# Five shared PSUM banks, a second MLP layer in two steps, and a shorter first guess of the inverse root, in a two-layer transformer

**Profile.** The page is one execution under the profiler, slowest core; times in us unless marked ns, Lnnn a source line. Parts: engine busy times, 40 slices in busy tenths (PEclk is TensorE's granted clock), DMA queues, the critical chain, the costliest instruction groups (busy, mean ns, idle before and its releaser), DMA issues.

```text
span 324.3 us, 7219 instructions
## 1 busy us (share of the span) xinstructions
PE 297.7 (92%) x2458; PEld 250.5 (77%) x2458; DVE 221.0 (68%) x535; ACT 205.8 (63%) x698; POOL 155.5 (48%) x289
## 2 busy tenths in 40 slices
PE   6999789899879889977998999999999999999986
PEld 6979567668757667756787787889878988898975
DVE  4864996799885797799768567774748863661431
ACT  3553799999987797885899845448654535531210
POOL 3728885778947725895423453642246231320000
PEclk9596987999999999999999999999999999999999
DMA  6997622020000100000000100000000000000000
GB/s 184 250 299 246 217 83 80 32 68 3 0 2 0 68 0 3 3 1 2 0 2 14 55 0 2 0 17 2 18 1 2 0 18 16 3 0 19 16 2 32
DMA packets 14035, 14.28 MB, mean 44 GB/s; under 512 B 1568, under 2 KB 12960, under 8 KB 14000
## 3 DMA queue, kind: packets, MB, share of 16 engines
q1 hardware_dynamic: 14000, 13.83, 14.0%
HBM read 12.76 MB, written 1.06 MB: 43 GB/s over the span
## 4 chain that ended last, share of the span: by engine, by line
PE 64%; DVE 18%; POOL 8%; issue 5%; ACT 2%; DMA 1%; SPq 1%; DVEq 0%; POOLq 0%; ACTq 0%
PE ps_linear L1572 16%; PE ps_hidden L1376 6%; PE ps_hidden L1378 6%; PE ps_hidden L1377 6%; PE ps_probs L1507 5%; DVE z L1264 3%; PE ps_linear L1542 3%; PE ps_output L1523 3%; DVE neg_max L1275 3%; PE ps_scores L1496 2%; PE ps_hidden L1396 2%; PE ps_scores L1406 2%; PE ps_linear L1376 2%; PE ps_scores L1491 2%; PE ps_turn L1412 2%
## 5 line engine op out<-in xcount | busy, mean ns | idle before, releaser
L986 ACT ACTIVATE z<-z,neg_max 128x128 f32<-128x128 f32 x128 | 49.6, 395 | 4.0 <-DVE neg_max L1275 4.0
L826 POOL TENSOR_TENSOR h_lo<-xn,h_hi 128x256 fp32r<-128x256 f32 x32 | 25.0, 783 | 36.7 <-ACT h_hi L950 36.6
L1006 ACT ACTIVATE probsT<-ps_probs 128x512 f32<-128x512 f32 x48 | 28.4, 591 | 16.9 <-PE ps_probs L1507 14.5
L1507 PE MATMUL ps_probs<-ident,z 128*128 128x128 f32 x192 | 30.9, 285 | 3.7 <-ACT probsT L1006 2.3
L1042 ACT ACTIVATE g_a<-ps_hidden 128x256 f32<-128x256 f32 x32 | 12.4, 386 | 32.1 <-PE ps_hidden L1378 31.0
L1572 PE MATMUL ps_linear<-WdT,g_h 128*128 128x256 f32 x128 | 29.4, 383 | 1.3 <-DVE g_h L1347 1.3
L1572 PE MATMUL ps_linear<-Wfc2T,g_h 128*128 128x256 f32 x128 | 29.3, 382 | 1.3 <-DVE g_h L1334 0.8
L880 POOL TENSOR_TENSOR z<-z,row_inv 128x512 f32<-128x512 f32 x16 | 17.1, 1067 | 27.8 <-DVE row_inv L1289 27.7
L1507 PEld LDWEIGHTS ps_probs<-ident,z 128*128 128x128 f32 x192 | 21.6, 142 | 8.0 <-ACT probsT L1006 3.4
L1572 PEld LDWEIGHTS ps_linear<-Wfc2T,g_h 128*128 128x128 f32 x128 | 23.7, 190 | 4.9 <-issue 1.1
L1572 PEld LDWEIGHTS ps_linear<-WdT,g_h 128*128 128x128 f32 x128 | 23.7, 190 | 4.8 <-issue 1.4
(11 more groups left out here) (171 smaller groups left out, 910.7 us busy)
## 6 DMA issues: line engine op xcount, KB each, us to landing
gamma<-gamma_scratch SPq DMA_DIRECT2D x8, 256.0 KB, 3.5
stage<-in_Wada SPq DMA_DIRECT2D x6, 256.0 KB, 4.9
X<-in_x SPq DMA_DIRECT2D x4, 256.0 KB, 3.8
stage<-in_Wqkv SPq DMA_DIRECT2D x4, 256.0 KB, 5.6
Wfc2T<-in_Wfc SPq DMA_DIRECT2D x1, 1024.0 KB, 7.1
stage<-in_Wfc SPq DMA_DIRECT2D x4, 256.0 KB, 3.6
WdT<-in_Wd SPq DMA_DIRECT2D x1, 1024.0 KB, 8.0
stage<-in_Wg SPq DMA_DIRECT2D x4, 256.0 KB, 2.6
```

What stands on the lines that cost most here:

```text
L826: pool.tensor_tensor(h_lo[:, m, :, j * P:(j + 1) * P], h_full[:, m, j, :, :], h_hi[:, m, :, j * P:(j + 1) * P].bitcast(F32), ALU.subtract) ...
L986: ins = act.activation(z[:, d, u, :], z[:, d, u, :], ACT.Exp, bias=neg_max[:, d, u:u + 1], accum_out=head_sum[:, n % 2, t, u, b:b + 1])
L1006: act.activation(probsT[:, G % 2, :, :], bank_of(key)[:, :].rearrange("p (u q) -> p u q", u=4), ACT.Copy).then_inc(is_freed(key)[0], 1)
L1507: ins = pe.transpose(bank[:, u * P:(u + 1) * P], z[:, G % DEEP, u, :], ident[:, :])
```

**Starting point.**

| what | before |
|---|---|
| time, median of 3 | 325.62 us |
| time of the profiled execution | 326.22 us |
| its span | 324.3 us |
| TensorE matmul busy | 297.7 us (92%) |
| VectorE (DVE) busy | 221.0 us (68%) |
| ScalarE (ACT) busy | 205.8 us (63%) |
| GpSimd (POOL) busy | 155.5 us (48%) |
| granted TensorE clock, mean | 0.968 |

**Reference program.**

```python
# layer 0; gamma, scale, shift come from silu(cond) @ Wada.T + bada
qkv = (ln(x) * (scale1 + 1) + shift1) @ Wqkv.T + bias
qn = q / max(norm(q), 1e-12) * sm;  kn = k / max(norm(k), 1e-12)
x = x + (softmax(qn @ kn.T + bias) @ v @ Wproj.T + bproj) * gamma1
h = gelu_tanh((ln(x) * (scale2 + 1) + shift2) @ Wfc1.T + bfc1)
x = x + (h @ Wfc2.T + bfc2) * gamma2
# layer 1
h = rms(x) * w * (1 + t @ tw.T)
x = x + softmax(rope(h @ Wq.T) @ rope(h @ Wk.T).T / sqrt(32)) @ (h @ Wv.T) @ Wo.T
h = rms(x) * w2 * (1 + t @ tw2.T)
x = x + (silu(h @ Wg.T) * (h @ Wu.T)) @ Wd.T
```

**Patch.** Turns, linear products, hidden tiles, turned probabilities, modulations and the second MLP layer take their banks from one pool of five. The second MLP layer is two steps of four inner tiles into one bank; the first waits for half of the gates, the second for all. The first guess of the inverse root is one DVE operation on the integer view instead of two. Two additions on POOL are written with a second operation, a multiplication by 1.0. The priorities are other numbers, and three assumed durations differ, so that the order of the steps and the bank of each differ too.

```diff
-BANK_KINDS = {"turn": ["turn"], "linear": ["linear"], "hidden": ["hidden0", "hidden1"],
-              "scores": ["scores"], "probs": ["probs"], "output": ["output"]}
+BANK_KINDS = {"shared": ["shared0", "shared1", "shared2", "shared3", "shared4"], "scores": ["scores"],
+              "output": ["output"]}
...
-        down_before = [("down", 2 * r - 1)] if r else []
+        down_before = [("down_end", 2 * r - 1)] if r else []
...
+        half_done = ("gelu" if layer == 0 else "gate", r, chunks // 2 - 1)
...
-            add(("down", n), "PE", 3.45, [done, ("load_whole", "Wfc2" if layer == 0 else "Wd"),
-                                        prev(("down",), n)], "linear", at=a)
-            add(("residual", "m", n), "DVE", 0.335, [("down", n), prev(("residual", "m"), n)]
+            add(("down", n), "PE", 1.73, [half_done, ("load_whole", "Wfc2" if layer == 0 else "Wd"),
+                                        prev(("down_end",), n)], "shared", at=a)
+            add(("down_end", n), "PE", 1.73, [done, ("down", n)], at=a)
+            add(("residual", "m", n), "DVE", 0.335, [("down_end", n), prev(("residual", "m"), n)]
...
-                pool.tensor_scalar(msq[:, k, 1:2], spread, LN_EPS, None, ALU.add).then_inc(rstd_mid[kind], 1)
+                pool.tensor_scalar(msq[:, k, 1:2], spread, LN_EPS, 1.0, ALU.add, ALU.mult).then_inc(rstd_mid[kind], 1)
...
-                pool.tensor_scalar(t, t, 1.875, None, ALU.add).then_inc(qk_root_step, 1)
+                pool.tensor_scalar(t, t, 1.875, 1.0, ALU.add, ALU.mult).then_inc(qk_root_step, 1)
...
-                dve.tensor_scalar(qk_t[:, j, :].bitcast(I32), qk_fl[:, j, :].bitcast(I32), 1, None,
-                                  ALU.logical_shift_right).then_inc(qk_halved, 1)
-                dve.wait_ge(qk_halved, o + 1)
-                dve.tensor_scalar(qk_r[:, j, :].bitcast(I32), qk_t[:, j, :].bitcast(I32), -1, ROOT_MAGIC, ALU.mult,
-                                  ALU.add).then_inc(qk_guess, 1)
+                dve.tensor_scalar(qk_r[:, j, :].bitcast(I32), qk_fl[:, j, :].bitcast(I32), -0.5, float(ROOT_MAGIC),
+                                  ALU.mult, ALU.add).then_inc(qk_guess, 1)
...
+            def down_tiles(n, tiles):
+                j, (b, _) = n % 2, PLAN[("down", n)]
+                name = "Wfc2" if layer_of(n) == 0 else "Wd"
+                for f in tiles:
+                    ins = pe.matmul(psum[b][:, 0:C], g_h[:, f, j * P:(j + 1) * P], WT1[name][:, f, :],
+                                    start=(f == 0), stop=(f == FT - 1))
+                return ins
...
             def down(n):
+                r, chunks = n // 2, FT // 2 if layer_of(n) == 0 else FT
+                take(("down", n))
+                pe.wait_ge(whole_loaded["Wfc2" if layer_of(n) == 0 else "Wd"], 16)
+                pe.wait_ge(g_ready, mlp_ord(r, chunks // 2 - 1) + 1)
+                down_tiles(n, range(FT // 2))
+
+            def down_end(n):
+                pe.wait_ge(g_ready, mlp_ord(n // 2 + 1, 0))
+                down_tiles(n, range(FT // 2, FT)).then_inc(filled[PLAN[("down", n)][0]], 1)
```

More of the change, by code:

```diff
@@ L82 @@
 SLOT, START, DUE_US = 0.0, 0.0, 0.0
-GROUP_US = [-6.5, -554.0]
-ATT_BASE = [-3890.5, -875.0, -147.0, -2073.0, 1326.5, -859.0, 551.0, 1266.0]
-MLP_BASE = [374.5, 2507.0, -998.5, -79.5, -1090.5, -2655.5, 3581.0, -1914.5]
+GROUP_US = [41.5, -871.5]
+ATT_BASE = [-4247.0, -1474.0, -480.5, -362.5, 1970.0, -2902.0, 13.0, 1115.0]
+MLP_BASE = [936.0, 5182.0, -1432.5, 1460.0, -2095.0, -3629.5, 3064.0, -4297.5]
 CHUNK_SHIFT = {
-    'Wfc1': 3051.0, 'Wg': 4947.0, 'Wkv': -232.0, 'Wq': 8011.0, 'Wqkv': 3139.5, 'Wu': -4501.0, 'ada': 1911.5,
-    'tw1': -2373.0, 'tw2': -367.0}
@@ L89 @@
-MLP_SPAN = [-1198.5, 1936.5]
+    'Wfc1': 1663.0, 'Wg': 11043.0, 'Wkv': -1865.5, 'Wq': 782.0, 'Wqkv': -310.0, 'Wu': -1596.0, 'ada':
+    3982.5, 'tw1': 1231.5, 'tw2': -4119.5}
+MLP_SPAN = [-1756.5, 2372.0]
 SHIFT = {
[L91 to L106, removed]
[3 rows of a table removed]
@@ new lines @@
+    'warm': 900.0, 'angles': -1785.5, 'attn_copy': -566.0, 'cond_silu': 4005.5, 'cond_tanh': -395.0, 'down':
+    770.0, 'exp': 3735.5, 'fc1': -4224.5, 'gamma_load': -2986.5, 'gamma_store': 1961.0, 'gate': 3029.5,
+    'gate_up': 1851.0, 'gelu': -3066.5, 'gelu_in': 2697.0, 'gelu_inner': 2248.0, 'head_clip': -1686.0,
+    'head_exp': 655.0, 'inv_copy': 1344.0, 'inv_spread': -1301.5, 'inv_turn': -2113.0, 'k_copy': 68.5,
+    'k_turn': 327.0, 'load': -2382.0, 'load_small': -1346.5, 'load_whole': 1867.0, 'load_x': -2503.0,
@@ new lines @@
+    'mask_add': -2144.0, 'modulate': 4963.5, 'modulated': -4323.0, 'norm_apply': -5841.0, 'norm_high':
+    -671.5, 'norm_low': 1191.5, 'norm_mod': 2162.0, 'norm_probs': -2225.5, 'norm_root': 7947.5,
+    'norm_stats': -5086.0, 'norm_turn': 1435.5, 'probs_copy': -1808.0, 'probs_turn': -1225.5, 'project':
+    1603.5, 'q_copy': -1030.5, 'q_turn': 1731.5, 'qk1_copy': 4688.0, 'qk1_turn': -7024.5, 'qk_copy':
+    -1153.0, 'qk_high': -2530.0, 'qk_low': -2547.0, 'qk_product': -6425.5, 'qk_root': 3086.0, 'qk_scale':
@@ new lines @@
+    -723.5, 'qk_square': -4428.0, 'qk_sum': 2208.5, 'qkv1_copy': -2082.5, 'qkv1_product': 4324.0,
+    'residual': -2880.0, 'residual_add': 1342.5, 'rope': 2200.0, 'row_inverse': 2943.5, 'row_max': -3435.0,
+    'scores': -273.5, 'sines': 3987.0, 'store': 5841.0, 'sum_inverse': -4514.0, 'tanh': 1781.0, 'v_copy':
+    -4408.5, 'v_product': -1038.0, 'values': -622.5, 'weight_high': -716.5, 'weight_low': 1438.0,
+    ('norm_stats', 'a'): -309.5, ('norm_stats', 'm'): -492.0, ('norm_root', 'a'): -591.5, ('norm_root',
@@ L112, in CHUNK_DUE @@
+    'm'): -1937.0, ('norm_apply', 'a'): -3225.5, ('norm_apply', 'm'): -1217.0, ('norm_turn', 'a'): -3185.5,
+    ('norm_turn', 'm'): -994.5, ('norm_mod', 'a'): -876.5, ('norm_mod', 'm'): -2069.0, ('norm_high', 'a'):
+    610.5, ('norm_high', 'm'): -1885.0, ('norm_low', 'a'): -506.5, ('norm_low', 'm'): 1107.0, ('residual',
+    'a'): 1476.0, ('residual', 'm'): -2311.0, ('residual_add', 'a'): 2771.5, ('residual_add', 'm'): 461.0,
+    'down_end': 2566.5}
 def CHUNK_DUE(c):
@@ L117 @@
 MOD_OF = {("ada", 2): 0, ("ada", 4): 1, ("ada", 3): 2, ("ada", 5): 3, ("tw1", 0): 4, ("tw2", 0): 5}
-BANK_KINDS = {"turn": ["turn"], "linear": ["linear"], "hidden": ["hidden0", "hidden1"],
-              "scores": ["scores"], "probs": ["probs"], "output": ["output"]}
+BANK_KINDS = {"shared": ["shared0", "shared1", "shared2", "shared3", "shared4"], "scores": ["scores"],
+              "output": ["output"]}
 BANKS = [b for kind in BANK_KINDS.values() for b in kind]
+KIND_OF = {b: kind for kind, banks in BANK_KINDS.items() for b in banks}
 CLOCK_WINDOW = 3.413
@@ L184, in list_steps @@
             add(("modulate", c), "PE", 0.9, [("load", c), ("cond_silu",)]
-                + [("modulate", q) for q in IS_ADA if IS_ADA[q] == IS_ADA[c] - 1], "hidden", at=due)
+                + [("modulate", q) for q in IS_ADA if IS_ADA[q] == IS_ADA[c] - 1], "shared", at=due)
             add(("modulated", c), "DVE", 0.3, [("modulate", c)] + ([("load_small",)] if CHUNKS[c][1] < 2 else []),
@@ L222, in norm @@
             add(("norm_turn", kind, n), "PE", 0.29, [("norm_apply", kind, n), prev(("norm_turn", kind), n)]
-                + [("modulated", c) for c in mods], "turn", at=a)
+                + [("modulated", c) for c in mods], "shared", at=a)
             add(("norm_mod", kind, n), "ACT", 0.7 if layer == 0 else 0.51, [("norm_turn", kind, n), prev(("norm_mod", kind), n)], frees=("norm_turn", kind, n), at=a)
@@ L243, in list_steps @@
                 w_ready = ("weight_low", CHUNK_AT[("Wqkv", 2)])
-                add(("qk_product", n), "PE", 1.55, [("norm_low", "a", n), w_ready, last_j.get(("qk", j))], "linear", at=a)
+                add(("qk_product", n), "PE", 1.55, [("norm_low", "a", n), w_ready, last_j.get(("qk", j))], "shared", at=a)
                 add(("qk_copy", n), "DVE", 0.6, [("qk_product", n), ("load_small",), last_j.get(("qk", j))], frees=("qk_product", n),
@@ L247, in list_steps @@
                 add(("qk_square", n), "ACT", 0.5, [("qk_copy", n), last_j.get(("pack", j))], at=a)
-                add(("v_product", n), "PE", 0.8, [("norm_low", "a", n), ("qk_product", n), ("weight_low", LAST_CHUNK["Wqkv"]), last_values], "linear", at=a + 0.1)
+                add(("v_product", n), "PE", 0.8, [("norm_low", "a", n), ("qk_product", n), ("weight_low", LAST_CHUNK["Wqkv"]), last_values], "shared", at=a + 0.1)
                 add(("v_copy", n), "DVE", 0.4, [("v_product", n), last_values],
                     frees=("v_product", n), at=a)
-                add(("qk_sum", n), "DVE", 1.3, [("qk_square", n), ("head_exp",), last_j.get(("qk", j))], at=a)
-                add(("qk_root", n), "Pool", 3.5, [("qk_sum", n)], at=a)
-                add(("qk_scale", n), "DVE", 1.0, [("qk_root", n)], at=a)
+                add(("qk_sum", n), "DVE", 1.17, [("qk_square", n), ("head_exp",), last_j.get(("qk", j))], at=a)
```

(32 more changed lines are left out.)

**Predicted.** The prediction took TensorE to bound the kernel, with slack in idle time and filler. Its terms, 3.5 + 2.5 + 0.5 = 6.5 us off 325.62, gave 319.1 us, range 312.5 to 324.5.

**After the run.** Faster: a run takes 4.4% less time than it did.

The changed kernel takes 309.65 us (median of 4 runs, 309.52 to 313.7) against 325.53 us before (the three executions above and a fourth): a ratio of 0.9559, with a 95% interval of 0.952 to 0.9598. The profiled execution is the one of 313.7 us, the slowest of the four, with a span of 311.6 us; its granted clock, 0.967 on average, is close to the 0.968 of the profile before, so the two traces can be laid side by side: 12.7 us less span.

What follows compares the result with a forecast made beforehand.

Steps and rivals of the forecast that it cites:

- bank waits that fall: TensorE steps waiting for their own predecessor's copy, 6.4 us in all: five interchangeable banks take off 3.5 us.
- the second MLP layer in two steps: First four inner tiles run while the last gates are made: 2.0 us at the end, 0.5 us at earlier MLPs.
- the shorter first guess: One of two DVE operations of 181 ns goes, eight times; little is on the chain, so 0.5 us.
- That TensorE bounds the kernel and has slack beyond its idle time: TensorE is busy 297.7 of 324.3 us, partly with filler, so slack is more than the 26.6 us idle.
- the order is fixed beforehand ... so I count 3.5 us: Of 6.4 us of bank waits only 3.5 us counted: order fixed, other engines nearly full in the attention stretches.
- For the end 2.0 us were counted: Last two sequences' second layer: the 1.3 us wait for the last gate and the 0.67 us filler go.
- 0.5 us for the same at earlier MLPs: MLPs before the last: running half the second layer while gates are made takes off another 0.5 us.
- The way to the other side: Half-done second layers and hidden tiles hold banks attention needs; time ends at about 328 us; slower had chance 0.13.

**Why the prediction was right in its direction and wrong in its size.**

The forecast was 319.1 us, faster, by three terms: 3.5 us from bank waits that fall, 2.5 us from the second MLP layer in two steps, 0.5 us from the shorter first guess. The kernel came to 309.65 us, 14.4 us less by the ratio where 6.5 us were forecast.

**The main cause.** The gain comes mainly from five interchangeable banks and a second layer in two steps, with an order made anew for both. With priorities fitted by equal effort, the old structure ran at 0.9933 of the time before, the pool alone at 0.984, the two steps alone at 0.9842, both together at 0.9641: 9.5 us for the two parts out of 14.4 us for the whole change. The rest is 2.2 us that new priorities give even in the old structure, and 2.7 us between the kernel with both parts and the changed one: 1.6 us of it went back with the operations of the first guess, not clear of the spread, and the rest is unexplained.

**That TensorE bounds the kernel and has slack beyond its idle time: right.** Idle time fell by 6.3 us and filler products by 7.2 us; the other work stayed as it was, within 0.8 us.

**The step that failed: "the order is fixed beforehand ... so I count 3.5 us".** The prediction took the order of the kernel before as given and priced the pool by the bank waits listed in it, 6.4 us (2.3 us of the probability turns for ScalarE's copy, 2.1 us of the k turn for the copy of q, 2.0 us of the projection for the copy of v). What a new order would give stood at nothing. With the old order kept and only the banks dealt from a pool, every one of those waits vanished and the kernel gained 2.1 us: the scores then waited 3.9 instead of 1.4 us for their own banks and 3.0 instead of 1.6 us for the copy of k, products 2.6 instead of 0.6 us for their low halves. So as a price of the waits 3.5 us was even too much. The larger part came with a new order: on top of the two steps, and with priorities fitted anew, the pool gave 6.5 us (from 5.1 to 11.7 us in all). Without the two steps little of this shows: the pool with new priorities gave 5.2 us, hardly more than the 2.1 us of the pool in the old order and the 2.2 us of new priorities in the old structure. The changed kernel's schedule kept PE busy for 74.72 instead of 69.91 us between 100 and 180 us, and layer 1's first gate product started at 170.1 instead of 177.8 us. The likely reason, argued and not shown, is that the waits in a trace leave out the steps that the scheduler never put there, because the bank was taken.

**The second layer in two steps, 2.5 us: both of its sizes are off.** For the end 2.0 us were counted. From the last gate's product to the end of the span it is 2.3 us less, but 1.7 us of that are products that were only moved ahead of the gate. From the first hidden product of the last pair on, with equal work left, the end gives 0.8 us: the wait for the last gate fell from 1.3 to 0.5 us, and fillers took up a part of the place. Only one of the last two sequences has its first half ahead of the last gate, as the second is held by the end of the first. The "0.5 us for the same at earlier MLPs" was the undersized term: fitted anew, the two steps are worth 3.0 us with the old banks and 6.5 us on top of the pool (0.984 to 0.9641). Why is argued: a step of 1.7 us that is ready after half the gates is work to put into the gaps of attention.

**Where the sum was lucky.** Beyond the new priorities alone, the pool alone gave 3.0 us and the two steps alone 3.0 us, close to the 3.5 and 2.5 us of the forecast. That is chance: in the old order the listed waits were worth 2.1 us, and the end, where most of the 2.5 us was counted, gave 0.8 us in the changed kernel. The forecast missed by what it put at nothing: 2.2 us of new priorities, 3.5 us that both parts give above the sum (if they are not spread), and most of the last 2.7 us.

**The first guess, 0.5 us: not settled.** Put back at an unchanged order, with the two additions on POOL, it cost 1.6 us by the ratios, with overlapping intervals. The prediction counted only the DVE operation; each addition of 1.875 on POOL also fell from 308 to 217 ns when it was written with a second operation.

**The way to the other side, 328 us by hidden tiles that starve attention of banks: it did not come.** The one bank wait of note left in the pool is 1.5 us. That priorities fitted to the structure are the reason is likely, and not shown.

**What stays open.** One order of each structure was timed, so how much of a difference of 1 or 2 us is the luck of a search is not known. The two steps were not run in the old order, so that they too pay by a new order is argued. That the two parts give more together than singly (9.5 against 6.0 us) may be spread: the intervals allow the plain sum, and the lengths that the schedulers planned are a plain sum (7.7 and 7.6 us singly, 15.5 us together). Why the changed kernel beats the one with both parts by 2.7 us is open too: the scheduler had planned it 1.3 us longer.

**What to carry to other kernels.**

When a program's order is planned with its buffers, the waits of the trace price only that order: a wait that is removed mostly turns into the next one (here 6.4 us of waits were worth 2.1 us). The larger gain came with smaller steps and an order made anew: there the same pool gave 6.5 us. So look at the sum of idle time and filler on the bounding engine in stretches where no engine is full (here 10 of 80 us idle between 100 and 180 us), and fit the order anew before a structure is judged. When a step is split, measure its gain between two points with the same work left, not from a point that some of the work has moved across: 2.3 us at the end were 0.8 us so. And time the kernels: here the plans put the structures in nearly the right order, but promised 15.5 us where the chip gave 9.5 us.

**What the runs showed of the hardware that was not expected.**

One operation more can be faster: on POOL, an addition of a constant on 128x32 took 308 ns alone and 217 ns as an addition followed by a multiplication by 1.0; on 128x1 it was 222 and 191 ns.

A thin stretch of TensorE's work can be paid twice, but need not be. The changed kernel took 313.7 us at a mean granted clock of 0.967 and 309.52 to 309.74 us in the other three runs at 0.983: some 4 us at the lower clock. In the profiled execution the clock fell here (columns as in the windows above):

```profile
88.00:92.00 4.00, 2.25 (x25) 1.68 (x23) 4.00 (x10) 3.50 (x8) 3.66 (x4) 0.95 0.09 23
92.00:96.00 4.00, 4.00 (x23) 2.78 (x23) 3.65 (x8) 2.82 (x5) 2.20 (x2) 0.50 0.13 47
96.00:100.00 4.00, 4.00 (x16) 3.24 (x15) 2.37 (x5) 1.24 (x4) 2.51 (x2) 0.69 0.00 0
```

TensorE was busy for 2.25 of 4 us while DVE was full; then the granted clock was 0.50, which is 1.2 of 2.4 GHz, and 0.69 in the next 4 us. The Trainium skill, TensorE: Matmul & The Clock Gate, Part 1, says that "the default state is throttled, and activity releases the throttle"; this trace agrees, with 0.50 after the thin stretch and 1.00 again from 100 us on. In the kernel before, two such stretches in a row left the clock at 1.00:

```profile
88.00:92.00 4.00, 2.73 (x41) 2.08 (x40) 3.53 (x9) 3.11 (x8) 2.65 (x4) 1.00 0.02 4
92.00:96.00 4.00, 2.23 (x19) 1.80 (x18) 3.79 (x7) 4.00 (x14) 1.32 (x1) 1.00 0.00 0
96.00:100.00 4.00, 4.00 (x36) 3.31 (x35) 1.69 (x6) 3.83 (x19) 3.34 (x4) 1.00 0.00 0
```

The other three runs of the changed kernel have no trace. The stretch above lowers the mean clock of the profiled one by 0.011 (3.4 of 311.6 us), so it cannot be all of the 0.016 between the runs; which falls they lack is not known.
